# The order of Pool's indirect transfers in a mixture-of-experts stage: which deals go ahead of which outputs

## The edit

Pool issues the same transfers in another order. Before: all 16 blocks of part one and 12 of part two; then the outputs of groups 0 to 3, each with three more blocks of part two behind it; the outputs of groups 4 to 8; and from group 9 to 16 three blocks of part three behind each group's outputs. After: all blocks of parts one and two; the outputs of groups 0 to 7; half of part three (12 blocks) in a row; then the outputs of groups 8 to 13 with two blocks behind each, and the outputs of the rest.

```diff
                 pool.wait_ge(S["cleared"], 32)
-                for i in range(28):
+                for i in range(PART0[2]):
                     deal(i)
-                for g in range(NGR):
+                for g in range(8):
                     hand_back(g)
-                    if g < 4:
-                        for i in range(28 + 3 * g, 31 + 3 * g):
-                            deal(i)
-                    if 9 <= g < 17:
-                        for i in range(13 + 3 * g, 16 + 3 * g):
-                            deal(i)
+                for i in range(PART0[2], NB - 12):
+                    deal(i)
+                for g in range(8, NGR):
+                    hand_back(g)
+                    if g < 14:
+                        deal(NB + 2 * g - 28)
+                        deal(NB + 2 * g - 27)
```

## The program it belongs to

```python
probs = softmax(x @ router_weight)
top_p, top_i = top_k(probs, 2)                       # 8 experts, 2 per token, capacity 1.25
top_p = top_p / sum(top_p)
...                                                  # within = place of a token in its expert
padded_tokens = zeros((8 * cap + 1, 128)).at[slot].set(x[tok_id])[:-1]
...
act = gelu(einsum('ech,ehf->ecf', exp_in, moe_w1), approximate=False)       # 128 -> 512
exp_out = einsum('ecf,efh->ech', act, moe_w2).reshape(8 * cap, 128)         # 512 -> 128
weighted = exp_out * padded_probs[:, None]
moe = zeros((N, 128)).at[padded_ids].add(weighted)
return hidden_after_attn + moe.reshape(S, B, 128)
```

## The kernel as it stood

| | |
|---|---|
| median of 3 runs | 2966.32 us (2960.86 to 2967.38) |
| profiled execution, its own time | 2962.47 us |
| its span | 2960.6 us |
| granted clock of TensorE, mean | 0.916 |
| TensorE busy | 2432.1 us (82%) |
| VectorE busy | 2032.5 us (69%) |
| ScalarE busy | 1512.9 us (51%) |
| Pool busy | 729.7 us (25%) |

### Profiler output for the unedited kernel

The page is one execution under the profiler, slowest core; times in us unless marked ns, Lnnn a source line. Parts: engine busy times, 40 slices in busy tenths (PEclk is TensorE's granted clock), DMA queues, the critical chain, the costliest instruction groups (busy, mean ns, idle before and its releaser), DMA issues. The chain is left out here.

```text
span 2960.6 us, 124965 instructions
## 1 busy us (share of the span) xinstructions
PE 2432.1 (82%) x47651; PEld 1876.4 (63%) x47651; DVE 2032.5 (69%) x5655; ACT 1512.9 (51%) x3472; POOL 729.7 (25%) x991
## 2 busy tenths in 40 slices
PE   1999986599997999799989769996299994488795
PEld 1788865477773444577764357774277773488795
DVE  5777769688885777688872468887688885724233
ACT  3566655366663333566654246666555653332221
POOL 1344310244440000000000233331000000676753
PEclk9999996699998999899999879998599996699997
DMA  8334423222240000000000011111211112356574
GB/s 236 89 93 96 95 60 135 48 62 59 61 129 29 0 0 0 18 12 12 12 7 1 0 30 25 25 25 40 71 25 26 25 24 67 117 186 201 157 242 139
DMA packets 285430, 198.44 MB, mean 67 GB/s; under 512 B 138037, under 2 KB 246363, under 8 KB 284887
## 3 DMA queue, kind: packets, MB, share of 16 engines
q1 hardware_dynamic: 254422, 142.55, 18.7%
q10 hardware_dynamic: 21888, 39.86, 4.2%
q0 software_dynamic: 8960, 13.87, 1.4%
HBM read 145.16 MB, written 55.75 MB: 68 GB/s over the span
## 5 line engine op out<-in xcount | busy, mean ns | idle before, releaser
L1062 ACT ACTIVATE ex<-ps 120x1024 f32<-120x1024 f32 (+1 forms) x640 | 620.3, 1021 | 409.6 <-PE ps L650 409.6
L1460 DVE TENSOR_REDUCE negmax<-ps 128x8 f32<-128x960 f32 (+1 forms) x640 | 745.2, 1165 | 96.8 <-PE ps L609 86.8
L665 PE MATMUL ps<-ex,vpad 120*32 120x128 f32 (+1 forms) x10240 | 348.0, 276 | 40.0 <-issue 15.2
L644 PE MATMUL ps<-qk 32*120 32x128 f32 (+1 forms) x10240 | 364.8, 278 | 2.7 <-issue 2.7
L2016 POOL TENSOR_SCALAR h_all<-h_all 128x480 bf16<-128x480 int32 (+1 forms) x128 | 232.4, 1815 | 495.3 <-PE ps L650 375.5
L665 PEld LDWEIGHTS ps<-ex,vpad 120*32 120x32 f32 (+1 forms) x10240 | 269.2, 110 | 121.1 <-issue 120.9
L644 PEld LDWEIGHTS ps<-qk 32*120 32x120 f32 (+1 forms) x10240 | 318.1, 184 | 3.5 <-issue 3.3
L2063 POOL DMA_INDIRECT slots<-xw,slot_of x128 | 130.6, 1020 | 532.3 <-DVEq L1867 493.9
L1444 DVE SCALAR_TENSOR_TENSOR qk<-ps,cols,cpack 128x480 f32<-128x480 f32 (+1 forms) x320 | 228.6, 714 | 43.4 <-ACT qk L1045 43.4
L2024 POOL TENSOR_TENSOR x<-x,rows 128x128 f32 (+1 forms) x192 | 86.8, 454 | 603.7 <-DMA rows<-in_rows 318.0
L1277 ACT ACTIVATE ex<-ps 128x512 f32<-128x512 f32 x152 | 89.7, 597 | 219.7 <-PE ps L976 219.7
(11 more groups left out here) (284 smaller groups left out, 4820.6 us busy)
## 6 DMA issues: line engine op xcount, KB each, us to landing
w_sb<-in_L_W ACTq DMA_DIRECT2D x152, 256.0 KB
h_all<-b_dram SPq DMA_DIRECT2D x256, 90.0 KB, 2.2
kv<-in_ctxT SPq DMA_DIRECT2D x256, 60.0 KB, 1.8
h_all<-in_mask SPq DMA_DIRECT2D x256, 60.0 KB, 1.9
slots<-xw SPq DMA_DIRECT2D x1, 10032.0 KB, 29.5
z<-xw SPq DMA_DIRECT2D x1, 8192.0 KB, 25.1
ffb<-slots SPq DMA_DIRECT2D x29, 264.0 KB, 3.4
b_dram<-h_all SPq DMA_DIRECT2D x64, 90.0 KB, 2.0
```

The source lines that it names most:

```text
L644: pe.matmul(bank(I, g)[:, k * P:(k + 1) * P], kblk[of, slot(I, 3), k * nk:(k + 1) * nk], qs[of, slot(I, 3), :], start=False, stop=False, s ...
L665: mm = pe.matmul(pv_ps[of, b * P:(b + 1) * P], vpad[0:nk, j, 2 * k + b, of], ex[0:nk, j, h * P:(h + 1) * P], start=b == 0 and k == 0, stop ...
L1062: act.activation(ex[0:nk, slot(I, 3), c * 1024:(c + 1) * 1024], pair_of(I, c)[0:nk].rearrange("p a n -> p (a n)"), ACT.Exp).then_inc(S["e_ ...
L1460: dve.tensor_reduce(negmax[:, slot(I, 3), 2 * HG * c:2 * HG * c + 2 * HG].rearrange("p (b a) -> p b a", b=2), pair_of(I, c)[:, :, 0:HG * n ...
```

## Timing with the edit

Slower: a run takes 0.97% more time than it did.

The changed kernel takes 2991.4 us (median of 4 runs, 2988.84 to 2992.34) against 2964.89 us before (4 runs, 2960.86 to 2967.38): ratio 1.0097, 95% interval 1.0084 to 1.0109, so 25 to 32 us slower; the medians are 26.5 us apart. The forecast of 18 us had the direction and the place right; the loss is about half as large again. The profiled spans are 2990.5 us and 2960.6 us.

The account below looks back on a forecast made before the run. Pool's indirect-transfer order bounds the last stage for the first ten groups and again up to group 20, then TensorE's period. Held outputs put group 20's product at 2816.5, an 18 us loss kept to the end: 2984 us, range 2974 to 2993.

Parts of the forecast that it names:

- the size of the lag: Last stage, group 20's product onward: a loss of 18 us that isn't won back.
- group 0's outputs would start 30 us later: Pool's start of group 0's outputs: 24 more deal transfers ahead move it from 2599.9 to about 2630.5.
- group 3's product would then wait until about 2637 and group 7's come at 2672: VectorE's products: group 3's not before about 2637, group 7's at about 2672 instead of 2661.9.
- the stated pace: TensorE after group 3's product, also routing the third part: 9.87 us a group.
- the routing of the third part would be ready at 2694.5: Third part's routing behind group 7's product: 10.5 us late, Pool idling 17 us until about 2694.5.
- 76 transfers stand from there to group 14's last output: Pool's queue from the third part's deals through group 14's outputs: 76 transfers at 1.29 us with small gaps.
- they land 2.3 us after that issue, at 2793.5: Group 14's outputs land at about 2793.5, which frees group 17's product.
- group 20's product would come at 2816.5, 18 us late: Three groups after group 17's product at TensorE's 7.68 us: 2816.5, against just ahead of 2798.7 before.
- the lag stays what it is at group 20: Groups after 20: both kernels run at TensorE's period, so the 18 us isn't won back.
- the part two deals, 22 us earlier, are worth nothing: Second part dealt about 22 us earlier, but TensorE stands at group 4 then.
- The other side: Last stage: buffers don't hold VectorE, longer deal run closes Pool's 10 us gap; about 2957 us; faster 0.04.

## Review

### Why the prediction was right in direction and too small

Predicted were 2984 us, 18 us slower, with a range of 2974 to 2993. Measured were 2991.4 against 2964.89 us; the time itself lies in that range, but the measured ratio of 1.0097 is 29 us on the earlier median of 2966.32, which the forecast started from, and so beyond it. In this stage, whose 64 blocks are routed in three parts and worked off in 38 groups, Pool issues two kinds of transfers in order: deals, which bring routed blocks to the experts' slots, and outputs, which carry a group's product out of one of five buffers. The change puts 12 blocks' deals (24 transfers) ahead of group 0's outputs and 24 more ahead of group 8's. The main cause of the loss is the forecast one: Pool issues one indirect transfer every 1.27 us, and each transfer that deals a block ahead of time holds back the outputs behind it; these hold the five output buffers, and VectorE and TensorE stand. The kernel itself shows it with two waits of VectorE, 30.8 us for group 0's outputs and 27.9 us for group 8's. With eight buffers instead of five, and Pool's new order kept, the same kernel takes 2946.2 us, 17 us less than the kernel before in the same session (2963.0), and both waits are gone.

The step that failed is the size of the lag: 18 us at group 20, which stays what it is to the end. It was 26.1 us at group 20, since the routing came later and an output landed later than forecast, and it then grew to 30.0 us, since the kernel before caught up right behind group 20. Step by step:

- That group 0's outputs would start 30 us later (forecast 2630.5): right, 2629.98. With only the deals of part two put ahead, and the third part's left in the old order, the kernel took 2978.8 us against 2963.0, so 16 us more.
- That group 3's product would then wait until about 2637 and group 7's come at 2672: right in the times, 2638.2 and 2673.3. The second doesn't follow from the stated pace, though: four groups at 9.87 us give 2676.5. They took 35.2 us, since group 4's product followed group 3's after 6.5 us; so that the time fits is luck.
- That the routing of the third part would be ready at 2694.5: 4.3 us short. Pool's first deal of that part came at 2698.84. Of this 1.3 us is group 7's product; another 1.3 us that VectorE now waited 1.65 us for TensorE's turn of group 10, which before was ready, since VectorE had been held by a buffer; and 1.0 us is the routing itself, 21.1 us instead of 20.1, in which VectorE waited 2.2 us for TensorE's sums instead of 1.4. The other 0.7 us is about the step from VectorE's last routing instruction, which ended at 2698.00, to Pool's deal.
- That 76 transfers stand from there to group 14's last output: right in number and pace (2698.84 to 2795.70, 75 intervals of 1.29 us). That they land 2.3 us after that issue, at 2793.5: short by 2.9 us. VectorE went on at 2800.88, 5.2 us after it. Four weight loads of 256 KB had been issued from 2793.68 on, and from 2796 to 2799 the DMA engines were 91% busy, moving 323 GB/s. The prediction had taken the quickest landing in the trace for every one, while 6 of the 15 landings that VectorE waited for in the kernel before took 4.1 to 5.4 us.
- That group 20's product would come at 2816.5, 18 us late: it came at 2824.0, 7.5 us after the forecast and 26.1 us late. 7.2 us of the 7.5 are the two terms above. The forecast left out 1.9 us between the landing and group 17's product, and allowed 23.0 us for the next three groups, which took 21.3: that these two nearly cancel is luck. 0.8 us more is that group 20's product had started at 2797.9 before, not 2798.7.
- That the lag stays what it is at group 20: it grew by 3.0 us. In the kernel before, TensorE stood ahead of group 20 with the next up multiplication done, and groups 21 and 22 followed after 6.8 and 5.5 us instead of 7.6. The changed kernel has no such groups after 20. Another 0.9 us came in between groups 22 and 37. The sum, 17.8 forecast + 7.5 + 0.8 + 3.0 + 0.9, gives the 30.0 us by which the last product is late.
- That the part two deals, 22 us earlier, are worth nothing: right. With only those moved, they were as early, and the kernel was slower by no less than the 13.1 us by which group 9's product lagged.
- The other side, that the buffers don't hold VectorE and 2957 us come out: it fell with the same two waits. The reading that the last deal sets the time fell too: with only the third part's deals moved, that deal was done 17 us earlier and the kernel was 10 us slower (2972.8 against 2963.0 us), and in the changed kernel it starts within 1 us of where it did before (2790.6 and 2789.7).

The cost of the two halves adds up: from the first group's product to the last, 340.9 us before, 356.4 and 355.6 us with one half each, 371.5 us with both. TensorE's clock doesn't carry the loss. In the stretch of the first wait (2604 to 2637) its granted clock was 0.78 against 0.95 before, and the multiplication after the wait took 5.45 us instead of 3.74; but from 2585 to 2830 six multiplications took 5.3 to 5.8 us in the changed kernel, and six took 5.2 to 5.9 us before. Nor is the late routing a cause apart from the buffers: with eight of them and the new order Pool's first deal of the third part came at 2676.2. What late routing would cost by itself wasn't tried.

What the late landing owes to the weight loads was seen beside them and not tried by itself, but the waits of the changed kernel fall in two groups. Eight of the 11 landings came 2.1 to 2.3 us after the last issue, with the DMA engines at most 32% busy in between; the other three came after 3.5, 5.2 and 5.6 us, with the DMA engines 64 to 98% busy. The Trainium skill (DMA: Bandwidth & Descriptors, section "Issuing engines are not separate DMA queues") says that DMAs of the scalar, sync and gpsimd engines all end up on the same 16 DMA engines and interleave; the 5.2 us beside 256 KB loads, against 2.3 us in a quiet stretch, agree with it.

### What to carry to other kernels

When one engine issues two kinds of transfers in order, a kind that only has to be early enough shouldn't go ahead of one that gives a buffer back: count the transfers between a product and the return of its buffer, and compare that with the buffers times the period of the consumer. The order and the number of buffers belong together: with five buffers the new order cost 27 us, with eight it was no slower than the old order with eight, and the buffers by themselves were worth 11.5 us by the medians (7.4 us inside the stage). When a lag is carried forward by a sum, take the end of the waits from stretches with the same traffic, and check whether the kernel before had slack to catch up right after the point where the sum ends.

### What the runs showed of the hardware that was not expected

- The landing of a small indirect store (four transfers of 64 KB for a group) ranges from 2.1 us after the last issue (2743.67 to 2745.79) to 5.6 us (2774.59 to 2780.20) in one and the same kernel, with the DMA engines 2% busy in the first stretch and 98% in the second. Pool's row says 0.97 us in both cases. The Trainium skill (Perfetto Trace Analysis, section "DMA Instruction — SWDGE (GPSIMD)") says that the profiler's end of such an instruction is when the descriptors are written and not when the data has moved; these rows agree.
- A few us come and go ahead of the edited code: the first group's product starts between 2580.3 and 2585.6 us in the six profiled kernels, with the same instructions up to there but for the three extra buffers in two of them. For effects of 10 us the distance between two events inside the stage was the steadier measure.
